# The sum of a sampling unit's two products, on VectorE instead of GpSimd

**Trace summary.** One profiled execution on the slowest core, in us unless ns is written; L12 is line 12 of the kernel. 1 busy time (PEld: TensorE's weight loads), 2 busy tenths in 40 slices (PEclk: granted clock), 3 DMA queues, 4 the chain that ended last, 5 costly groups with the idle time before them and its releaser, 6 DMA issues.

```text
span 1148.3 us, 16022 instructions; the slowest of 8 cores (1140.1 to 1148.3 us)
## 1 busy us (share of the span) xinstructions
PE 1096.2 (95%) x5014; PEld 592.5 (52%) x5014; DVE 811.0 (71%) x1359; ACT 719.5 (63%) x980; POOL 354.0 (31%) x303
## 2 busy tenths in 40 slices
PE   4589999999999999999999999999899999999997
PEld 2444455555454555445555555455445566555463
DVE  7655789755777985687898646786788865669362
ACT  3257667676676776766676677666676655766231
POOL 1001345432232333333354323333343322333200
PEclk9789999999999999999999999999999999999999
DMA  5507766744676565556665546556664564465021
GB/s 130 153 11 167 167 138 136 154 104 117 148 151 147 125 138 123 122 127 147 155 144 141 115 104 146 148 133 161 150 170 137 133 150 98 120 146 146 20 57 30
DMA packets 71125, 146.69 MB, mean 128 GB/s; under 512 B 17609, under 2 KB 36189, under 8 KB 70914
## 3 DMA queue, kind: packets, MB, share of 16 engines
q1 hardware_dynamic: 70754, 145.52, 54.0%
q10 hardware_dynamic: 288, 0.15, 0.1%
HBM read 129.54 MB, written 16.09 MB: 127 GB/s over the span
## 4 chain that ended last, share of the span: by engine, by line
PE 87%; DVE 6%; DMA 3%; issue 2%; ACT 2%; SPq 0%; POOL 0%; POOLq 0%; DVEq 0%; ACTq 0%
PE ring L962 34%; PE ring L965 32%; PE ps_acc L934 5%; PE ring L838 2%; PE ring L801 2%; PE ring L947 2%; DMA u<-samp_d 2%; PE ring L742 1%; PE ring L919 1%; PE ring L881 1%; PE ring L868 1%; PE ring L775 1%; PE ring L792 1%; PE ring L851 1%; DMA u<-in_x 1%
## 5 line engine op out<-in xcount | busy, mean ns | idle before, releaser
L553 POOL TENSOR_TENSOR early<-early 128x392 f32<-128x392 f32 (+3 forms) x288 | 348.8, 1211 | 723.1 <-DVE early L1577 708.9
L962 PE MATMUL ring<-early,tab 128*128 128x392 f32 (+3 forms) x1152 | 493.2, 510 | 5.0 <-DVE early L1564 5.0
L965 PE MATMUL ring<-early,tab 128*128 128x392 f32 (+3 forms) x1152 | 481.0, 499 | 0.0
L1577 DVE SCALAR_TENSOR_TENSOR early<-early,ring 128x392 f32<-128x392 f32 (+3 forms) x576 | 313.0, 565 | 194.5 <-PE ring L965 181.8
L965 PEld LDWEIGHTS ring<-early,tab 128*128 128x128 f32 x1152 | 219.1, 190 | 167.8 <-issue 34.8
L962 PEld LDWEIGHTS ring<-early,tab 128*128 128x128 f32 x1152 | 206.1, 190 | 176.9 <-issue 82.3
L1198 ACT ACTIVATE early<-spread,y_bias 128x784 f32<-128x784 f32 (+1 forms) x288 | 264.0, 964 | 41.8 <-POOL early L553 36.9
L1190 ACT ACTIVATE early<-spread,y_bias 128x784 f32<-128x784 f32 (+1 forms) x144 | 139.9, 972 | 70.6 <-PE ring L965 56.8
L1564 DVE TENSOR_SCALAR early<-early 128x784 f32<-128x784 f32 (+1 forms) x144 | 146.3, 1016 | 5.0
L1191 ACT ACTIVATE early<-early,ones 128x784 f32<-128x784 f32 (+1 forms) x144 | 140.4, 975 | 4.7
L1562 DVE TENSOR_SCALAR early<-spread,y_bias 128x784 f32<-128x784 f32 (+1 forms) x144 | 98.3, 683 | 7.9 <-DMA spread<-rows_d 3.4
(11 more groups left out here) (164 smaller groups left out, 685.6 us busy)
## 6 DMA issues: line engine op xcount, KB each, us to landing
spread<-rows_d SPq DMA_DIRECT2D x192, 392.0 KB, 5.4
spread<-rows_d SPq DMA_DIRECT2D x64, 448.0 KB, 6.2
spread<-rows_d SPq DMA_DIRECT2D x48, 196.0 KB, 5.9
rows_d<-fields SPq DMA_DIRECT2D x96, 55.1 KB
spread<-rows_d SPq DMA_DIRECT2D x16, 224.0 KB, 5.3
rows_d<-fields SPq DMA_DIRECT2D x32, 63.0 KB
point_d<-u SPq DMA_DIRECT2D x4, 406.0 KB, 3.7
u<-point_d SPq DMA_DIRECT2D x4, 406.0 KB
```

The costliest lines, as they stand in the source:

```text
L553: nc.gpsimd.tensor_tensor(live(s, sums[:, s // QUAD % 2, s % QUAD, :]), live(s, weight_y[:, s // 2 % 2, 0, s % 2, :]), live(s, weight_y[:, ...
L962: nc.tensor.matmul(live(s, bank), tab[:, scene, 0, j * 128:(j + 1) * 128], live(s, clamp_x[:, s // 2 % 2, 0, s % 2, :]), start=True, stop= ...
L965: nc.tensor.matmul(live(s, bank), tab[:, scene, 1, j * 128:(j + 1) * 128], live(s, clamp_x[:, s // 2 % 2, 1, s % 2, :]), start=False, stop ...
L1577: v.scalar_tensor_tensor(rows, rows, 1.0, live(s, bank), ALU.min, ALU.mult)\
```

**Starting point.**

| what | value |
| --- | --- |
| time, median of 3 runs | 1150.58 us (1149.25 to 1180.31) |
| the profiled execution's own time | 1150.11 us |
| its span (slowest core) | 1148.3 us |
| TensorE (PE) busy | 1096.2 us, 95% |
| VectorE (DVE) busy | 811.0 us, 71% |
| ScalarE (ACT) busy | 719.5 us, 63% |
| GpSimd (POOL) busy | 354.0 us, 31% |
| GpSimd's sums (L553), 288 of them | 348.8 us, 1211 ns each |
| VectorE's products (L1577), 576 of them | 313.0 us, 565 ns each |

**Computes.**

```python
g_lt = (1 + (qltx - px)) * (1 + (qlty - py))
...
xo = g_lt[:, None] * gather(qltx, qlty) + g_rb[:, None] * gather(qrbx, qrby) + g_lb[:, None] * gather(qltx, qrby) + g_rt[:, None] * gather(qrbx, qlty)
...
return conv2d(xo, wc, 1, stride=KS)
...
amp3 = deform_conv(amp, wp_a, bp_a, wc_a)
pha3 = deform_conv(pha, wp_p, bp_p, wc_p)
```

**Patch.** GpSimd's loop over the units is taken out. VectorE does the same addition as the last instruction of its own unit, behind the two products, once both have been written. The tiles, their buffers and the semaphores that the sum raises stay the same.

```diff
-            def unit(s):
-                for _ in range(2):
-                    evacuated(pool, fill())
-                wait(pool, folded, s // QUAD - 1)
-                wait(pool, summed, s)
-                nc.gpsimd.tensor_tensor(live(s, sums[:, s // QUAD % 2, s % QUAD, :]),
-                                        live(s, weight_y[:, s // 2 % 2, 0, s % 2, :]),
-                                        live(s, weight_y[:, s // 2 % 2, 1, s % 2, :]), ALU.add).then_inc(summed, 1)
-
-            program(stage, unit=unit)
...
+                filled = []
                 for j in range(2):
 
                     dve.wait_ge(relu_ready, 2 * (s // 2) + j + 1)
                     n = fill()
+                    filled.append(n)
                     bank = full(dve, n)
                     rows = live(s, weight_y[:, s // 2 % 2, j, s % 2, :])
                     v.scalar_tensor_tensor(rows, rows, 1.0, live(s, bank), ALU.min, ALU.mult)\
                         .then_inc(ring_free[n % RING], 1)
+                for n in filled:
+                    evacuated(dve, n)
+                wait(dve, folded, s // QUAD - 1)
+                v.tensor_tensor(live(s, sums[:, s // QUAD % 2, s % QUAD, :]),
+                                live(s, weight_y[:, s // 2 % 2, 0, s % 2, :]),
+                                live(s, weight_y[:, s // 2 % 2, 1, s % 2, :]), ALU.add).then_inc(summed, 1)
```

More of the change, by code:

```diff
@@ L543, in _ @@
                     pool.wait_ge(sel_ready, PB * b + i + 1)
-            def stage(name, th=0, br=0, b=0):
-                yield
-            def unit(s):
-                for _ in range(2):
-                    evacuated(pool, fill())
-                wait(pool, folded, s // QUAD - 1)
-                wait(pool, summed, s)
-                nc.gpsimd.tensor_tensor(live(s, sums[:, s // QUAD % 2, s % QUAD, :]),
-                                        live(s, weight_y[:, s // 2 % 2, 0, s % 2, :]),
-                                        live(s, weight_y[:, s // 2 % 2, 1, s % 2, :]), ALU.add).then_inc(summed, 1)
-            program(stage, unit=unit)
         @block.sync
```

**Outcome.** Run time went up by 0.59%.

The kernel with the change takes 1156.02 us (median of 5 runs, 1154.73 to 1157.41), against 1149.42 us before (median of 5 on the same chip). The ratio is 1.0059, with a 95% interval of 1.0043 to 1.0075: slower by 0.6%, clear of the noise and within 2%.

The account below looks back on a forecast made before the run. The prediction took TensorE to bound the kernel, busy 1096.2 of 1148.3 us. From 1150.6 us it added 6 for dense stretches and took off 1 for the tail: about 1155 us, range 1147 to 1174 us.

Parts of the forecast that it names:

- TensorE bounds: Where the change acts, TensorE was taken to bound the kernel: busy 1096.2 of 1148.3 us, 87% of the chain of waits.
- That the old sum was not on its path: GpSimd has 0% of the chain of waits, so taking the sum off GpSimd shortens nothing by itself.
- The window in which TensorE was busy only 7.55 of 10 us: A dense 10 us before the change, with VectorE busy 9.31 us and TensorE down to 7.55 us.
- What VectorE gains and loses: VectorE's busy time: 811 + 171 - 62 = 920 us, 80% of the span, still under TensorE.
- The additions: On VectorE, 288 added instructions of 0.56 us each, so 161 us.
- The wait for the second product: On VectorE, waiting until the second product is written, estimated to add 10 us.
- The second clamp's relief: On VectorE, 144 second clamps each save about 0.43 us without GpSimd, 62 us.
- Dense stretches run over by 3 to 9 us: Where VectorE is nearly full, load grows 1.3 us in 10; some fifteen stretches overrun up to about 1 us each.
- The tail gains under 1 us: At the kernel's end, the shorter sum saves under 1 us.
- The way to a slower end: Clamps do not shorten, TensorE waits for VectorE throughout the dense third: about 1180 us; slower by over 2% got 0.12.

**Why the prediction was right, and in which steps it was not.**

**The main cause.** The change puts 165.5 us of additions on VectorE. In some stretches of the sampling VectorE then delivers its clamped positions late, so that TensorE, which bounds the kernel, waits: 5.8 us between units on every core, for 2.7 us on average before. With the sums cut to 56 of up to 448 columns, at the same place and with the same waits, the kernel took 1150.04 us (0.9986 of before, 0.9971 to 1.0002), and with the whole sums 1156.02 us (1.0059). The change is slower by 0.6% and not by more because GpSimd's silence makes VectorE's other instructions shorter: with GpSimd kept busy with work of the same size beside the changed kernel, the time was 1.0389 of before.

**The time: right.** 1155 us with a range of 1147 to 1174 us were predicted, 1156.02 us measured.

**TensorE bounds: right. That the old sum was not on its path: not quite.** The forecast went by GpSimd's share of 0% in the chain of waits and had nothing become faster by taking GpSimd's 348.8 us away. On the slowest core before, TensorE had waited for GpSimd's sums three times at the fold, 3.3 us together, which is 0.3% of the span; after the change one such wait of 1.4 us, for VectorE's sum, is left. So the change also gave TensorE 1.9 us back on that core. The window in which TensorE was busy only 7.55 of 10 us, which the forecast took as a sign of VectorE's load, held such a wait: 1.24 us for GpSimd's sum, beside 1.25 us for the clamp.

**What VectorE gains and loses: right in kind, too small in the relief.** Forecast was 811 + 171 - 62 = 920 us of busy time; measured were 874.9 us. The additions took 165.5 us for the 161 forecast. The wait for the second product, forecast at 10 us, is idle time and came to 27.3 us; it cost nothing, as the kernel with short sums had the same 27.3 us and the time of before. The second clamp's relief was 62.0 us for 62. What was left out is that other VectorE instructions had been slowed as well: 6.5 us came off the first clamp and 33.1 us off the rest.

The way in which the two engines hinder each other is seen in the kernel with GpSimd kept busy. A GpSimd subtraction ran from 535.91 to 537.13 us, and the first clamp that began inside it took 1.21 us in place of 0.62 and ended 0.43 us behind it, as if most of its work had been done after GpSimd had let go. The product, which reads one of its operands from PSUM, was not slowed by GpSimd: 565 ns before, 566 ns after. The Trainium skill, in "SBUF — State Buffer", section "SBUF: two separate sides", describes a port pair that VectorE and GpSimd share as "an exclusive lock, not a bandwidth split"; it goes for a whole instruction to whichever starts first, a GpSimd instruction or a VectorE instruction in a two-port mode or with two SBUF inputs. The slowed clamp and the unslowed product agree with it. Less than a whole instruction's lock shows where VectorE's sum, with its two SBUF inputs, started first: the GpSimd subtraction that began 0.04 us behind that sum of 0.57 us took 1.22 us, some 0.2 us more than the shortest of the old sums (1.00 us); spans on GpSimd are rough.

**Dense stretches run over by 3 to 9 us: right in size and in kind, wrong in count and load.** The units' stretch grew by 4.3 us, from a mean of 976.2 to 980.6 us over the eight cores; TensorE's waits in it account for 3.1 us, and the rest is not traced. The forecast had some fifteen dense stretches, up to 1 us each, in which VectorE's load grows by 1.3 us in 10. There are nine waits, 0.21 to 1.21 us. Seven of them do come where VectorE had been busy over 9.7 of the 10 us up to the same matmul before the change, four of these in one stretch that begins with this window of the kernel before:

```profile
170.00:180.00 10.00, 10.00 (x42) 5.50 (x41) 9.93 (x14) 5.92 (x9) 5.63 (x4) 1.00 0.68 141
```

But the load there did not grow, as the relief and the additions about cancel: in the first of the two windows that the forecast took as examples, VectorE was busy 9.93 of 10 us before and 9.75 after for the same TensorE work, and TensorE waited in neither. The two longest waits, 1.21 and 1.11 us, come where VectorE had been busy only 8.86 of 10 us. The one of 1.21 us lies where GpSimd had cost the clamps nothing: the second clamps at the two ends of that stretch took 0.63 and 0.57 us before the change, and the same after it, so the two sums between them weigh in full. More waits came than went, and that the sum came out near the 6 us forecast is partly luck: the waits for GpSimd's sum that went and the larger relief were left out, and 1.5 us of the measured rise lie ahead of the units.

**The tail gains under 1 us: right in the wait, not seen in the time.** The wait at the last fold fell from 1.8 to 1.4 us on every core. From the start of the last interpolation matmul to the end the cores took 71.0 us on average before and 71.2 us after.

**The way to a slower end: its condition did not come, its price was too low.** It said that if the clamps do not shorten, the kernel takes 1180 us. They shortened, the second by the 62 us forecast. In the kernel in which GpSimd was kept busy, so that VectorE had the sums and the hindrance both, the time was 1196.66 us in the profiled run; part of that is TensorE's granted clock, which on its slowest core fell to 0.50 behind five waits, a cost that the 1180 us left out.

**Where the sum stands does not matter.** With every sum moved behind the next unit's clamps, no clamp between units was late any more on six of the eight cores, and TensorE waited for the sums instead, on the slowest core 8.7 us in seven waits over the whole span. On the two cores that finished the units first, these took 980.8 us, as in the changed kernel (980.4 to 980.7 us): the same late work, another one last in line.

**What stays open.** The median rose by 6.6 us, the units' stretch in the profiled runs by 4.3 us. Part of the rest lies ahead of the units, where the cores took 97.1 us on average before and 98.6 us after. The values scatter by core from 95.7 to 102.5 us in the profiled run after, and the additions all come later. With short sums, where the time was that of before, this part took 97.9 us on average. So it may be chance; no run settles it.

**What to carry to other kernels.**

When work moves onto an engine with idle time, its mean idle share is not what counts, but whether in its densest stretches it still delivers ahead of the engine that bounds; 76% busy was too much here. When work moves off GpSimd, price the relief of VectorE's other instructions too, from instances in the trace where GpSimd happens to stand idle: here it gave back 101.6 of 165.5 us. When two windows before and after are compared, line them up by the same instruction and not by the time since the start. With an engine that is late because it has too much to do, another order of its instructions only changed who waits here; shortening them is what helped.

**What the runs showed of the hardware that was not expected.**

An idle time of 2 us can cost TensorE more than 2 us, on some cores and not on others. In the kernel with every sum moved behind the next unit's clamps, every core has the same wait of 2.00 us early on. Core 0 around it, then core 3, in windows of 5 us (the number behind the five engines is the granted clock):

```profile
145.00:150.00 5.00, 3.00 (x15) 0.92 (x13) 4.55 (x10) 1.79 (x2) 0.00 (x0) 1.00 0.11 35
150.00:155.00 5.00, 5.00 (x16) 2.96 (x16) 4.68 (x10) 3.41 (x6) 0.00 (x0) 1.00 0.62 179
155.00:160.00 5.00, 5.00 (x22) 3.06 (x21) 3.84 (x8) 3.70 (x6) 0.00 (x0) 1.00 0.53 156
```

```profile
150.00:155.00 5.00, 3.00 (x14) 0.89 (x12) 4.51 (x10) 1.51 (x2) 0.00 (x0) 0.87 0.11 39
155.00:160.00 5.00, 5.00 (x8) 2.33 (x9) 3.38 (x8) 3.04 (x6) 0.00 (x0) 0.50 0.62 153
```

On core 3 TensorE had idled for 2.00 of 5 us, and the granted clock then stood at 0.50, the level of 1.2 GHz, for the next 5 us, with 8 matmuls. The wait came 5.3 us later on core 3 than on core 0, so the same work on core 0 is that of 150 to 155 us: 16 matmuls, at 1.00. The clock fell in this way on cores 1 and 3, at the end of this wait and of another of 2.3 us near 517 us, and on cores 2 and 5 at the end of one of 2.1 us near 555 us. Core 3's units took 985.9 us, core 0's 980.8 us: by estimate its 10.2 us at half the clock are worth these 5.1 us. Cores 6 and 7, whose clock did not fall, were late for another reason: two more waits near 820 us, 3.1 and 3.8 us together. So the cores of that kernel took 980.8 to 985.9 us for the units though its late work was much the same. Behind the waits of the changed kernel between units, 1.21 us at most, the granted clock stayed at 1.00 on all cores, and its eight cores lie within 0.3 us.
